# A graph layer with a mixture of experts on one core: z transposed by VectorE and transfers instead of TensorE, its rounding remainder taken on GpSimd

## The chip, the cores and the metric

The kernel runs on one core of one Trainium2 chip. The metric is the device time of one execution in microseconds. One execution was recorded by the hardware profiler; the rows below are from it.

## The reference

The input is x, 10000 nodes of 512 float32 values, with 2500 edges (src, dst). Three steps follow one another:

```python
z   = layernorm(x)
x1  = x + relu(segment_sum(norm[:, None] * (z @ W.T + b)[row], col))   # edges and one self loop for each node
xn  = layernorm(x1)
out = x1 + sum_e combine[:, e] * mlp_e(xn) + mean_j shared_mlp_j(xn)    # 16 experts of width 32, top 4; 2 shared
```

The kernel sums over edges ahead of the matrix product: for each node it forms z as the scaled, normalised x plus the sum gathered for the node, and multiplies that by W. All matrix products are float32 to nearly full accuracy: each operand is split into a rounded part (`hi`, type float32r) and the remainder (`lo`), and three products are added up.

## The kernel before, in words

The opening (about 200 us) sorts out the edges, writes the edge sums to a table in HBM and prepares the weights. Then 20 groups of 500 nodes (4 tiles of 125 partitions, j = 0 to 3) are worked through in a software pipeline. Nothing is scheduled by a tool: each engine has a program written out by hand, `first`, then `body(k, u)` once a group, and semaphores join them. Engines work in the order in which their program is written. The bodies 0 and 1 stand before a loop of four rounds of four bodies; the last two stand behind it.

In the body of group u, TensorE computes the expert layer of group u, the gnn product of group u+1 and the transposes of z of group u+2. Its order is: five groups of 12 matmuls `ffn1` (L1303; the turn of the logits, L1283, stands inside the third), `turn_comb` (L1342), `gnn` 0 (L1277), `spread_comb` 0 and 1 (L1354), `gnn` 1, `turn_z` 0 (L1246), `spread_comb` 2 and 3, `gnn` 2, `turn_z` 1, `gnn` 3, `turn_z` 2, `ffn2` 0 (L1321, L1330), `turn_z` 3, `ffn2` 1, `turn_xn` 0 and 1 (L1258), `ffn2` 2, `turn_xn` 2 and 3, `ffn2` 3.

How z of a group comes about:
- GpSimd `rows_for` (L486 to L490) clears `u_tile`, and `fetch` (L494) gathers the edge sums with four indirect transfers. `ln1` (L468 to L480, L505 to L509) turns VectorE's statistics into scale and bias; it ends with L509. `ln2` is the same for the second norm (it ends with L522).
- ScalarE `scale1` (L616) writes `z_tile`, once `ln1` is complete; VectorE `add_edges` (L930) adds the gathered sums.
- TensorE `turn_z` transposes a tile to PSUM; ScalarE `z_hi` (L631) writes the rounded part `zT_hi`, and VectorE `z_low` (L937) the remainder `zT_lo`. `gnn` reads both.

ScalarE's order in a body is: copy of the logits (L675), gelu of the shared experts, gelu 0, tanh, gelu 1, tanh (L644, L654), `scale1` of u+2, gelu 2, gelu 3, the copy of the turned combine weights (L691), `h_high` and `z_hi` in turn (L649, L631), `scale2` (L625) and `xn_hi` (L637) of u+1. The copy of L691 is followed on VectorE by the subtraction of L1082, and that one is what `spread_comb` 0 waits for:

```python
                if m == 0:
                    pe.wait_ge(h_lo_ok, 6 * g + 2)
```

VectorE `residual1` (L951, and statistics L956) adds the gnn result, `residual2` (L962) the expert result; `xn_low` is L943. SP's queue stores the finished group and then loads the group four further on.

## Time and profile before

| | |
|---|---|
| runs | 1013.67, 1014.27 and 1016.52 us; median 1014.27 |
| profiled execution | 1016.15 us; its span in the trace 1014.4 us |
| granted TensorE clock, mean over the span | 0.959 of full |
| busy share of the span | TensorE 93%, weight loads 76%, VectorE 66%, ScalarE 41%, GpSimd 35% |
| chain that ended last | TensorE 84%, GpSimd 7%, idle by the profile 4%, VectorE 3%, DMA 1% |
| bytes | HBM read 55.06 MB, written 25.60 MB |

The span is the time between the first and the last recorded instruction; the execution is some 2 us longer. PE is TensorE's matmuls, PEld its weight loads, DVE is VectorE, ACT is ScalarE, POOL is GpSimd, SPq is the queue on which SP issues transfers. A busy matmul row is longer than the distance to the next one, because matmuls are pipelined; the distances between starts tell the rate. The clock is given as a share of full, 1.00 being 2.4 GHz and 0.50 being 1.2 GHz.

### The profile page before, as it was taken

The page shows a single profiled execution, that of the slowest core. Times are in us where ns is not written, and L with a number is a line of the kernel's source. Part 1 is how long each engine was busy: PE and PEld are TensorE (multiplying, and loading weights), DVE is VectorE, ACT ScalarE, POOL GpSimd, SP SyncE. Part 2 cuts the span into 40 slices and gives each one's busy share as a digit, 9 for nine tenths or more (in the row PEclk, how much of TensorE's full clock was granted, in tenths as well). Part 3 has the DMA queues.
Part 4 walks back from the last instruction along what each step waited for, and adds up shares of the span by engine and source line. Part 5 has one row for each costly group of instructions (what it writes and reads, how often), then busy time and mean ns, then how long its engine had stood idle before and what let it go on. Part 6 is the DMA issues. An engine that isn't in the chain of part 4 may idle for free.

```text
span 1014.4 us, 14242 instructions
## 1 busy us (share of the span) xinstructions
PE 944.6 (93%) x4512; PEld 774.1 (76%) x4512; DVE 671.8 (66%) x1530; ACT 418.3 (41%) x697; POOL 358.9 (35%) x705
## 2 busy tenths in 40 slices
PE   6458388999999999999999999999999999999997
PEld 6347267788888888888888878888888888888885
DVE  6867757675866668576675766658566675766544
ACT  3353226444453434443343443444534344443331
POOL 8887753415143240522415133140422415231010
PEclk9577778999999999999999999999999999999999
DMA  6855230021130311303022030311303123010111
GB/s 162 181 147 129 81 92 10 8 84 49 42 91 3 88 47 45 91 1 89 14 77 78 13 92 5 85 50 41 90 2 90 29 62 89 1 49 1 41 41 41
DMA packets 47266, 61.61 MB, mean 61 GB/s; under 512 B 34867, under 2 KB 34867, under 8 KB 42192
## 3 DMA queue, kind: packets, MB, share of 16 engines
q1 hardware_dynamic: 21432, 51.23, 17.8%
q0 software_dynamic: 25760, 9.42, 4.5%
q8 instruction: 43, 0.70, 0.3%
q14 instruction: 31, 0.25, 0.1%
HBM read 55.06 MB, written 25.60 MB: 80 GB/s over the span
## 4 chain that ended last, share of the span: by engine, by line
PE 84%; POOL 7%; issue 4%; DVE 3%; DMA 1%; ACT 0%; POOLq 0%; DVEq 0%
PE ps L1303 27%; PE ps L1330 22%; PE ps L1277 21%; PE ps L1321 4%; PE ps L1258 3%; PE ps L1246 3%; PE ps L1354 2%; POOL x_tile L407 2%; POOL sums L436 1%; PE ps L1283 1%; POOL u_tile L494 1%; PE ps L1342 1%; DMA u_tile<-edge_sums,row_idx 1%; DVE z_tile L930 1%; POOL e_sc L420 0%
## 5 line engine op out<-in xcount | busy, mean ns | idle before, releaser
L468 POOL TENSOR_TENSOR sc<-st 125x4 f32<-125x4 f32 x40 | 10.6, 265 | 523.2 <-DVE st L956 441.3
L962 DVE TENSOR_TENSOR x_tile<-ps,x_tile 125x512 f32<-125x512 f32 x80 | 55.3, 691 | 126.8 <-PE ps L1330 126.8
L1330 PE MATMUL ps<-w_hi,h_hi 128*125 128x512 f32 x320 | 127.4, 398 | 0.0
L1330 PE MATMUL ps<-w_hi,h_lo 128*125 128x512 f32 x320 | 126.8, 396 | 0.0
L1330 PE MATMUL ps<-w_lo,h_hi 128*125 128x512 f32 x320 | 126.6, 396 | 0.0
L1303 PE MATMUL ps<-xT_hi,w_hi 128*128 128x500 f32 x400 | 112.9, 396 | 3.3 <-DVE x_tile L962 1.6
L494 POOL DMA_INDIRECT u_tile<-edge_sums,row_idx x80 | 103.2, 1290 | 35.5 <-issue 35.5
L1303 PE MATMUL ps<-xT_hi,w_lo 128*128 128x500 f32 x400 | 107.9, 391 | 0.0
L1303 PE MATMUL ps<-xT_lo,w_hi 128*128 128x500 f32 x400 | 107.5, 390 | 0.0
L649 ACT ACTIVATE h_hi<-hid 128x500 fp32r<-128x500 f32 x80 | 48.4, 624 | 131.7 <-DVE hid L968 131.7
L1277 PE MATMUL ps<-wg_hi,zT_hi 128*125 128x512 f32 x320 | 92.6, 412 | 1.3 <-DVE x_tile L951 1.3
L631 ACT ACTIVATE zT_hi<-ps 128x500 fp32r<-128x500 f32 x80 | 46.6, 583 | 112.9 <-PE ps L1246 112.8
L1277 PE MATMUL ps<-wg_hi,zT_lo 128*125 128x512 f32 x320 | 88.7, 400 | 0.0
L1303 PEld LDWEIGHTS ps<-xT_hi,w_hi 128*128 128x128 f32 x400 | 74.4, 191 | 18.4 <-DVE x_tile L962 2.0
L1277 PE MATMUL ps<-wg_lo,zT_hi 128*125 128x512 f32 x320 | 88.2, 398 | 0.0
L1303 PEld LDWEIGHTS ps<-xT_hi,w_lo 128*128 128x128 f32 x400 | 75.8, 189 | 15.8
L1303 PEld LDWEIGHTS ps<-xT_lo,w_hi 128*128 128x128 f32 x400 | 75.6, 189 | 15.7
L951 DVE SCALAR_TENSOR_TENSOR x_tile<-ps,x_tile 125x512 f32<-125x512 f32 x80 | 54.8, 685 | 43.8 <-PE ps L1277 43.8
L644 ACT ACTIVATE hid<-ps,b 128x500 f32<-128x500 f32 x80 | 53.9, 674 | 48.1 <-PE ps L1303 48.0
L1277 PEld LDWEIGHTS ps<-wg_hi,zT_lo 128*125 128x125 f32 x320 | 60.4, 189 | 15.5
L1330 PEld LDWEIGHTS ps<-w_hi,h_hi 128*125 128x125 f32 x320 | 59.6, 186 | 16.0 <-DVE h_lo L973 0.7
L1330 PEld LDWEIGHTS ps<-w_lo,h_hi 128*125 128x125 f32 x320 | 59.8, 187 | 15.7
(204 smaller groups left out, 1817.3 us busy)
## 6 DMA issues: line engine op xcount, KB each, us to landing
x_tile<-in_x SPq DMA_DIRECT2D x20, 896.0 KB
out<-x_tile SPq DMA_DIRECT2D x19, 896.0 KB
edge_sums<-sums SPq DMA_DIRECT2D x4, 672.0 KB
x_tile<-in_x SPq DMA_DIRECT2D x20, 104.0 KB
out<-x_tile SPq DMA_DIRECT2D x19, 104.0 KB
edge_sums<-sums SPq DMA_DIRECT2D x4, 448.0 KB
u_tile<-edge_sums,row_idx POOLq DMA_INDIRECT x80, 3.7
dst_bc<-in_dst SPq DMA_DIRECT2D x1, 1220.7 KB
```

The lines of the kernel that those rows point to most:

```text
L494: gp.indirect_dma_start(u_tile[0:P, j, :], None, table, bass.IndirectOffsetOnAxis(row_idx[0:P, j:j + 1], 0), bounds_check=table_end, oob_i ...
L631: sc.activation(zT_hi[:, j, :, :].rearrange("p c q -> p (c q)"), ps[:, TR[j % 2], 0:KC * P], ACT.Copy).then_inc(zT_hi_ok, 1)
L644: sc.activation(hid[:, m, :], ps[:, BANK[1 + m], 0:GN], ACT.Gelu, bias=b1[:, m:m + 1]).then_inc(act_done, 1)
L649: sc.activation(h_hi[:, m, :], hid[:, m, :], ACT.Copy).then_inc(h_hi_ok, 1)
L951: v.scalar_tensor_tensor(out=x_j, in0=ps[0:P, BANK[5 + j], :], scalar=0.0, in1=x_j, op0=ALU.max, op1=ALU.add).then_inc(x1_done, 1)
L962: v.tensor_tensor(x_j, ps[0:P, BANK[9 + j], :], x_j, ALU.add).then_inc(out_ready, 1)
L1246: op = t.transpose(ps[:, TR[j % 2], c * P:(c + 1) * P], z_tile[0:P, j, c * 128:(c + 1) * 128], ident[0:P, 0:P])
L1258: op = t.transpose(ps[:, TR[j % 2], c * P:(c + 1) * P], xn_tile[0:P, j, c * 128:(c + 1) * 128], ident[0:P, 0:P])
L1277: op = t.matmul(ps[0:P, BANK[5 + j], :], lhs[:, j, c, :], rhs[:, c, :], start=n == 0, stop=n == 3 * KC - 1)
L1303: op = t.matmul(ps[:, BANK[pos], 0:GN], lhs[:, c, m, :], rhs[:, c, :, :].rearrange("p j q -> p (j q)"), start=n == 0, stop=n == 3 * KC - 1)
L1321: t.matmul(ps[0:P, BANK[9 + j], :], lhs[:, MC, j * P:(j + 1) * P], rhs[:, MC, :], start=n == 0, stop=False)
L1330: op = t.matmul(ps[0:P, BANK[9 + j], :], lhs[:, m, j * P:(j + 1) * P], rhs[:, m, :], start=False, stop=m == MC - 1 and n == 2)
```

## The change

From group 2 on, `turn_z` and `z_hi`/`z_low` from PSUM fall away. VectorE transposes `z_tile` in blocks of 32x32 into a new tile `z_blocks` (`z_turn`). Sixteen transfers on SP's queue then move the blocks back into the space of `z_tile`, each from 32 partitions to 32 partitions with 4 runs of 512 bytes, so that z stands there transposed (the view `z_cols`). ScalarE rounds it from there into `zT_hi` (`z_high`, four times), and GpSimd subtracts (`z_rest`, four times) into `zT_lo`. The first two groups keep TensorE's transposes. `scale1`, which writes `z_tile`, now waits until `z_rest` of the group before is complete, and `gnn` waits for all four parts of `zT_lo`. The last 32 partitions of `z_tile` are cleared once.

The core of the diff:

```diff
+            def move_z(k, u):
+                g, _, _ = steps(k, u)
+                sp.wait_ge(z_blocked, J * (g - 1))
+                for a in range(4):
+                    for q in range(4):
+                        sp.dma_start(z_cols[32 * q:32 * (q + 1), :, a, :, :].rearrange("p c j r -> p c (j r)"),
+                                     z_blocks[32 * a:32 * (a + 1), :, :, :].rearrange("p (c q) j r -> p c q (j r)", q=4)[:, :, q, :]
+                                     ).then_inc(z_moved, 16)
...
             def body(k, u):
+                move_z(k, u + 2)
                 store(k, u)
                 load(k, u + XS)
...
+            def z_rest(k, u, c):
+                g, _, _ = steps(k, u)
+                pool.wait_ge(zT_hi_ok, J * g + c + 1)
+                if c == 0:
+                    pool.wait_ge(gnn_done, J * g)
+                hi = f32(zT_hi[:, :, c, :]).rearrange("p j (a r) -> p a j r", r=32)
+                gp.tensor_tensor(zT_lo[:, :, c, :].rearrange("p j (a r) -> p a j r", r=32), z_cols[:, c, :, :, :], hi,
+                                 ALU.subtract).then_inc(zT_lo_ok, 1)
...
                 ln1(k, u + 2)
                 ln2(k, u + 1)
+                for c in range(KC):
+                    z_rest(k, u + 2, c)
...
-                for j in range(J):
-                    after(act, z_turned, J * (g - 1) + j + 1)
+                if early:
+                    act.wait_ge(z_padded, 1)
+                else:
+                    act.wait_ge(zT_lo_ok, J * g)
...
+            def z_high(k, u, c):
+                g, _, _ = steps(k, u)
+                if c == 0:
+                    act.wait_ge(z_moved, 256 * (g - 1))
+                    act.wait_ge(gnn_done, J * g)
+                sc.activation(zT_hi[:, :, c, :].rearrange("p j (a r) -> p a j r", r=32), z_cols[:, c, :, :, :],
                               ACT.Copy).then_inc(zT_hi_ok, 1)
...
                     for j in range(J):
                         xn_hi(k, u + 1, j)
+                if more == 2:
+                    for c in range(KC):
+                        z_high(k, u + 2, c)
...
+            def z_turn(k, u):
+                g, _, _ = steps(k, u)
+                after(dve, z_moved, 256 * (g - 2))
+                for j in range(J):
+                    dve.wait_ge(z_ready, J * g + j + 1)
+                    v.transpose(z_blocks[:, :, j, :], z_tile[:, j, :].rearrange("p (b f) -> p b f", f=32)).then_inc(z_blocked, 1)
...
                     residual1(k, u + 1, 3)
                 if more == 2:
-                    z_low(k, u + 2, 2)
+                    z_turn(k, u + 2)
                 residual2(k, u, 0)
...
-                elif more:
-                    pe.wait_ge(zT_lo_ok, J * (g + 1) + j + 3)
+                else:
+                    after(pe, xT_lo_ok, J * (g - 1) + j + 3)
...
-                pe.wait_ge(zT_lo_ok, J * g + j + 1)
+                pe.wait_ge(zT_lo_ok, J * (g + 1) if steady else J * g + j + 1)
```

GpSimd's program between the end of `ln2` in body 0 and the start of `ln1` in body 1, before (`sc1`, `sc2` are the small tiles of scales of the two norms, `table_row` the row numbers of the table):

```order
L522 TENSOR_TENSOR sc2<-zero4,sc2 125x4
L486 COPY row_idx<-table_row 125x4
L487 MEMSET u_tile 125x2048
L490 TENSOR_TENSOR sc1<-dis,zero4 125x4
L494 DMA u_tile<-edge_sums,row_idx 125x512 x4
L468 TENSOR_TENSOR sc1<-st1 125x4
```

and the same place of the changed kernel, with its own line numbers:

```order
L538 TENSOR_TENSOR sc2<-zero4,sc2 125x4
L546 TENSOR_TENSOR zT_lo<-z_tile,zT_hi 128x4x4x32 x4
L502 COPY row_idx<-table_row 125x4
L503 MEMSET u_tile 125x2048
L506 TENSOR_TENSOR sc1<-dis,zero4 125x4
L510 DMA u_tile<-edge_sums,row_idx 125x512 x4
L484 TENSOR_TENSOR sc1<-st1 125x4
```

The four `z_rest` now stand between `ln2` and everything that GpSimd does for the next group.

ScalarE's program from `scale1` in body 0 to the copy of the logits in body 1, before (`ps` is PSUM):

```order
L691 ACTIVATE h_hi<-ps 48x500
L649 ACTIVATE h_hi<-hid 128x500 x2
L631 ACTIVATE zT_hi<-ps 128x500
L649 ACTIVATE h_hi<-hid 128x500 x2
L631 ACTIVATE zT_hi<-ps 128x500 x3
L625 ACTIVATE xn_tile<-x_tile1,sc2 125x512 x4
L637 ACTIVATE xT_hi<-ps 128x4x125 x4
L675 ACTIVATE logits_f<-ps 128x500
```

and of the changed kernel:

```order
L648 ACTIVATE z_tile<-x_tile2,sc1 125x512 x4
L684 ACTIVATE hid<-ps,b1 128x500 x2
L731 ACTIVATE h_hi<-ps 48x500
L689 ACTIVATE h_hi<-hid 128x500 x4
L657 ACTIVATE xn_tile<-x_tile1,sc2 125x512 x4
L677 ACTIVATE xT_hi<-ps 128x4x125 x4
L671 ACTIVATE zT_hi<-z_tile 128x4x4x32 x4
L715 ACTIVATE logits_f<-ps 128x500
```

The four copies to `zT_hi` moved from among the `h_high` to the end of the body, behind `xn_hi` and ahead of the next body's logits.

## Rows read from the trace of the kernel before

**Rows 1.** The page: busy time of each engine; granted clock in 40 slices.
```profile
PE 944.6 (93%) x4512; PEld 774.1 (76%) x4512; DVE 671.8 (66%) x1530; ACT 418.3 (41%) x697; POOL 358.9 (35%) x705
...
PEclk9577778999999999999999999999999999999999
```

**Rows 2.** Busy time by engine in one stretch, then granted clock, DMA share, GB/s.
```profile
200.00:1000.00 800.00, 796.45 (x3831) 651.70 (x3830) 531.48 (x1237) 335.91 (x567) 224.91 (x534) 1.00 0.18 50
```

**Rows 3.** The chain that ended last, one body: start us, us, what.
```profile
544.13 0.85 PE ps L1258 x8
...
548.25 5.65 PE ps L1303 x25
...
565.45 0.45 PE ps L1354 x2
...
575.61 0.43 PE ps L1246 x4
...
587.12 0.85 PE ps L1258 x8
```

**Rows 4.** Timeline of GpSimd: start us, us, instruction, idle before it and its releaser.
```profile
538.29 1.80 POOL L487 MEMSET u_tile<- 125x2048 f32 x1
...
545.90 1.27 POOL L494 DMA_INDIRECT u_tile<-edge_sums,row_idx  x1 [0.30 <-issue]
551.45 0.20 POOL L468 TENSOR_TENSOR sc<-st 125x4 f32<-125x4 f32 x1 [4.28 <-DVE st L923]
...
555.02 0.20 POOL L509 TENSOR_TENSOR sc<-s_node,sc 125x4 f32<-125x4 f32 x1 [0.17 <-POOL sc L507]
...
581.55 0.18 POOL L486 COPY row_idx<-table_row 125x4 uint32 x1 [0.34 <-issue]
```

**Rows 5.** Timelines of ScalarE and VectorE, from the second `xn_hi` pair to `spread_comb` 0.
```profile
544.60 1.07 ACT L637 ACTIVATE xT_hi<-ps 128x500 fp32r<-128x500 f32 x2 [2.46 <-PE ps L1258]
...
558.22 2.92 ACT L616 ACTIVATE z_tile<-x_tile,sc 125x512 f32<-125x512 f32 x4
561.05 0.66 ACT L644 ACTIVATE hid<-ps,b 128x500 f32<-128x500 f32 x1
...
562.95 0.57 ACT L691 ACTIVATE h_hi<-ps 48x500 fp32r<-48x500 f32 x1
...
563.55 0.67 DVE L1082 TENSOR_TENSOR h_hi<-ps,h_hi 16x500 fp32r<-16x500 f32 x1 [0.21 <-ACT h_hi L691]
```

**Rows 6.** Timelines of VectorE (`residual1` 3) and of ScalarE (`scale2`).
```profile
576.09 0.68 DVE L951 SCALAR_TENSOR_TENSOR x_tile<-ps,x_tile 125x512 f32<-125x512 f32 x1
576.80 0.69 DVE L956 BATCH_NORM_STATS2 st<-x_tile 125x6 f32<-125x512 f32 x1
...
581.24 2.93 ACT L625 ACTIVATE xn_tile<-x_tile,sc 125x512 f32<-125x512 f32 x4 [0.92 <-POOL sc L522]
```

**Rows 7.** Groups by line and shape: busy us, mean ns, idle before, releaser.
```profile
L937 DVE TENSOR_TENSOR zT_lo<-ps,zT_hi 128x500 fp32r<-128x500 f32 x8 | 5.3, 664 | 0.7 <-ACT zT_hi L631 0.7
...
L631 ACT ACTIVATE zT_hi<-ps 128x500 fp32r<-128x500 f32 x8 | 4.7, 583 | 10.6 <-PE ps L1246 10.6
...
L402 POOL CAST expert_of<-expert_f 128x512 fp32r<-128x512 f32 x1 | 0.7, 655 | 0.1
```

**Rows 8.** Timeline of SP's queue; last, the weight loads' time from issue to landing.
```profile
53.59 2.94 SPq L304 DMA_DIRECT2D edge_sums<-sums  x4
...
549.17 0.86 SPq L317 DMA_DIRECT2D out<-x_tile  x2
...
DMA to landing us min/median/max: 3.4/5.5/8.6
```

**Rows 9.** The opening: timeline of TensorE, then two stretches as in rows 2.
```profile
55.87 0.76 PE L1199 MATMUL ps<-e_hi,same 125*125 125x512 f32 x1 [3.10 <-DVE low_rows L821]
...
56.00:61.00 5.00, 5.00 (x12) 3.90 (x13) 4.96 (x11) 1.64 (x4) 4.03 (x6) 0.50 1.00 297
62.00:65.00 3.00, 3.00 (x15) 2.40 (x14) 0.03 (x1) 3.00 (x5) 2.39 (x3) 1.00 0.26 40
```

More of the change, by code:

```diff
@@ L177, in gnn_moe @@
         z_tile = sb("z_tile", [128, J, D])
-        zT_hi, zT_lo = sb("zT_hi", [128, J, KC, P], F32R), sb("zT_lo", [128, J, KC, P], F32R)
+        zT_hi, zT_lo = sb("zT_hi", [128, J, KC, 128], F32R), sb("zT_lo", [128, J, KC, 128], F32R)
+        z_blocks = sb("z_blocks", [128, D // 32, J, 32])
+        z_cols = z_tile[:, :, :].rearrange("p j d -> p (j d)").rearrange("p (c a j r) -> p c a j r", a=4, j=J, r=32)
         xn_tile = sb("xn_tile", [128, J, D])
@@ L216, in gnn_moe @@
         z_scaled, z_ready, z_turned = sem("z_scaled"), sem("z_ready"), sem("z_turned")
+        z_padded, z_blocked, z_moved = sem("z_padded"), sem("z_blocked"), sem("z_moved")
         zT_hi_ok, zT_lo_ok = sem("zT_hi_ok"), sem("zT_lo_ok")
@@ L355, in _ @@
             for u in range(G - XS, G - 1):
+                if u + 2 < G:
+                    move_z(0, u + 2)
                 store(0, u)
@@ L608, in _, with scale1 @@
             wg_high(3)
-            def scale1(k, u):
+            def scale1(k, u, early=False):
                 g, slot, _ = steps(k, u)
                 act.wait_ge(ln1_done, LN1 * (g + 1))
+                if early:
+                    act.wait_ge(z_padded, 1)
+                else:
+                    act.wait_ge(zT_lo_ok, J * g)
                 for j in range(J):
-                    after(act, z_turned, J * (g - 1) + j + 1)
+                    if early:
+                        after(act, z_turned, J * (g - 1) + j + 1)
                     sc.activation(z_tile[0:P, j, :], x_tile[slot][0:P, j, :], ACT.Identity,
@@ L656, in first @@
             def first():
-                scale1(0, 0)
+                scale1(0, 0, early=True)
                 for j in range(J):
                     z_hi(0, 0, j)
-                scale1(0, 1)
+                scale1(0, 1, early=True)
                 for j in range(J):
@@ L693, in body @@
                 h_high(k, u, 1)
-                if more == 2:
-                    z_hi(k, u + 2, 0)
                 h_high(k, u, 2)
                 h_high(k, u, 3)
-                if more == 2:
-                    z_hi(k, u + 2, 1)
-                if more == 2:
-                    z_hi(k, u + 2, 2)
-                    z_hi(k, u + 2, 3)
                 if more:
@@ L882, in _ @@
             dve.wait_ge(prior_rows, 4 * (NS - 1))
+            v.memset(z_tile[96:128, :, :], 0.0).then_inc(z_padded, 1)
             v.memset(lg[0:P, :, E:E + TOP], LOWEST).then_inc(main_free, 1)
@@ L1089, in body @@
                     residual1(k, u + 1, 1)
-                if more == 2:
-                    z_low(k, u + 2, 0)
                 h_low(k, u, 0)
@@ L1097, in body @@
                     residual1(k, u + 1, 2)
-                if more == 2:
-                    z_low(k, u + 2, 1)
                 h_low(k, u, 2)
@@ L1104, in body @@
                 if more == 2:
-                    z_low(k, u + 2, 2)
+                    z_turn(k, u + 2)
                 residual2(k, u, 0)
-                if more == 2:
-                    z_low(k, u + 2, 3)
                 residual2(k, u, 1)
@@ L1248, in turn_z, with turn_xn @@
                 op.then_inc(z_turned, 1)
-            def turn_xn(k, u, j, more):
+            def turn_xn(k, u, j):
                 g, _, _ = steps(k, u)
@@ L1276, in gnn @@
                     for c in range(KC):
-                        op = t.matmul(ps[0:P, BANK[5 + j], :], lhs[:, j, c, :], rhs[:, c, :], start=n == 0, stop=n == 3 * KC - 1)
+                        op = t.matmul(ps[0:P, BANK[5 + j], :], lhs[:, j, c, 0:P], rhs[:, c, :], start=n == 0, stop=n == 3 * KC - 1)
                         n += 1
@@ L1367, in first @@
                 gnn(0, 1, 1, steady=False)
+                pe.wait_ge(zT_lo_ok, 2 * J)
                 for j in range(J):
-                    turn_xn(0, 0, j, True)
+                    turn_xn(0, 0, j)
             def body(k, u, more=2):
@@ L1382, in body @@
                     gnn(k, u + 1, 1)
-                if more == 2:
-                    turn_z(k, u + 2, 0)
                 early = not more
@@ L1395, in body @@
                     gnn(k, u + 1, 2)
-                if more == 2:
-                    turn_z(k, u + 2, 1)
-                if more:
                     gnn(k, u + 1, 3)
-                if more == 2:
-                    turn_z(k, u + 2, 2)
                 if early:
@@ L1405, in body @@
                     ffn2(k, u, 0, more)
-                if more == 2:
-                    turn_z(k, u + 2, 3)
                 if early:
@@ L1412, in body @@
                 if more:
-                    turn_xn(k, u + 1, 0, more == 2)
-                    turn_xn(k, u + 1, 1, more == 2)
+                    turn_xn(k, u + 1, 0)
+                    turn_xn(k, u + 1, 1)
                 ffn2(k, u, 2, more)
                 if more:
-                    turn_xn(k, u + 1, 2, more == 2)
-                    turn_xn(k, u + 1, 3, more == 2)
+                    turn_xn(k, u + 1, 2)
+                    turn_xn(k, u + 1, 3)
                 ffn2(k, u, 3, more)
```

8 lines of the change are left out of this document (4 added, 4 removed).

## The prediction

> **What bounds the kernel now.** I read the page first: TensorE is busy 93% of the span, and its granted clock is nine tenths or more in every slice from the eighth on [rows 1]. Between 200 and 1000 us it is busy 796 of 800 us at granted clock 1.00, that is at 2.4 GHz [rows 2]. Then the chain that ended last, over one body of the loop: nothing but TensorE pieces, one behind the other. The pair of transposes `turn_xn` 2 and 3 starts at 544.13 and again at 587.12, so one body takes 42.99 us [rows 3]. Whatever leaves TensorE's queue is gained, until something else arrives late; and what arrives late is found on the other engines' queues, which run in the order in which they are written. So I read next, for one body, the timelines of GpSimd [rows 4], ScalarE and VectorE [rows 5, 6].
>
> **What is removed from TensorE.** Four pieces `turn_z` of 0.43 us in each body with a z two groups ahead (bodies 0 to 17) [rows 3]: 4 x 0.432 x 18 = 31.1 us. The profiled execution took 1016.15 us, so with nothing late it would take 985.0 us, and a body 42.99 - 1.73 = 41.26 us. That is the best case, not the forecast.
>
> **What now hangs in a ring.** The order of GpSimd puts `z_rest` of group u+2 behind `ln2` and ahead of the next body's `rows_for`, `fetch` and `ln1`. `z_rest` waits for ScalarE's `z_high`, which waits for sixteen transfers, which wait for four VectorE transposes, which stand behind `residual1` 3. And `ln1`, queued behind it all, is what ScalarE's `scale1` waits for; behind `scale1` stand gelu 2, gelu 3 and the copy of the turned combine weights, without which TensorE can't run `spread_comb` 0. I count from t = 0, the start of `spread_comb` 0 (565.45 before), round to the next one.
>
> - The last gnn group ends at 575.61 before; without the two `turn_z` ahead of it, t = 9.3 [rows 3].
> - VectorE reaches `residual1` 3 by about 9.6 (two `z_low` of some 0.6 us are gone from its queue ahead of it). It and the statistics take 0.68 + 0.69, ending 1.4 us after the start [rows 6]: 11.0.
> - Four 32x32-block transposes of 128x512. No row of before has one. Nearest is VectorE's subtraction of 128x500, 664 ns [rows 7]; I take 0.65 each, below 0.58 (ScalarE's copy of 128x500 [rows 7]), above 1.3 (twice). End: 13.6. The removed `z_low` rows took as much, so VectorE's load is unchanged.
> - Sixteen transfers of 32 partitions x 4 runs of 512 B, 1 MB in all, on SP's queue. SP takes 0.43 us an issue with two in a row, and 0.73 us where four with runs of 2 KB follow one another [rows 8]. I take 0.45, since each carries only 128 runs: the last starts 0.1 + 15 x 0.45 = 6.85 us later. From issue to landing the shortest small weight load took 3.4 us [rows 8]. Landed: 13.6 + 6.85 + 3.4, or 23.9. Bounds: at 21.5 they no longer matter, since ScalarE is busy with `xn_hi` until then (`turn_xn` 2, 3 ends at 20.8, the last copy 0.7 later [rows 3, 5]); at 0.73 us an issue they land at 28.1.
> - First `z_high`, 0.6 us by its PSUM twin of 583 ns [rows 7], and hand-over: 24.6. The other three run ahead of GpSimd.
> - Four `z_rest`, two-input subtractions of 128x512 on GpSimd. The nearest row is its one-input cast of 128x512, 655 ns [rows 7]. With two inputs I take twice its work over 0.1 us of fixed part: 1.2 us each; below 0.66, above 1.75 (three times the work). With hand-over: 29.5.
> - `rows_for` and `fetch`: 0.34 idle ahead of the copy, 0.13 from its start to the clearing of `u_tile`, then 8.88 from there to the end of the fourth gather: 9.4 [rows 4]. 38.9. In the trace before, this block stood right behind `ln2`, from 581.55 on, in time in which GpSimd now waits.
> - `ln1`: 551.45 to 555.22, 3.8 us, and 0.2 of start [rows 4]: 42.9.
> - `scale1` four times 0.7 us, two gelus of 0.67, the copy of 0.57, VectorE's subtraction of 0.67 [rows 5], less what overlaps: 5.3. Next `spread_comb` 0 at 48.2.
>
> TensorE alone would be there at 41.26. So it idles some 7 us in each of bodies 1 to 17 (the first `ln1` behind a `z_rest` is in body 1, the last `scale1` in body 17).
>
> On the subtraction, the Trainium skill (GPSIMD Engine Reference, Performance versus the Vector engine) gives about 2.6 cycles per element for a two-input operation at 1.2 GHz, hence an estimate of 1.1 us for 512 elements; "use DVE for elementwise" is its rule, and it speaks against this move. With 1.1 in the place of 1.2 the ring would be 0.4 us shorter and the sum 7 us less. No two-input row of this width is in the trace before.
>
> **The clock.** The idle time comes in one piece. In the opening stretch TensorE stood idle for 3.10 us until 55.87; from there it ran at granted clock 0.50 (1.2 GHz) from 56 to 61 us, twelve 512-column matmuls at 0.43 us from start to start, against 0.23 at full clock from 62 us on [rows 9]. So behind each 7 us gap I expect the same: 12 x 0.195 = 2.3 us lost over `spread_comb` and the gnn group 1. This stretch lies inside the ring, ahead of `residual1` 3, where VectorE has 0.3 us to spare: the ring grows by 2.1 to 50.3 us.
>
> **The sum.** 985.0 + 17 x (50.3 - 41.26) = 985.0 + 153.7 = 1138.7 us, for an execution like the profiled one. The median of the runs, 1014.27, is 1.9 lower, so 1137.
>
> **Edits that cost nothing.** The pad rows cleared once; `turn_xn` 0 and 1 no longer waiting for `z_low` (TensorE has no idle time at them now); `turn_xn` 0 now comes 1.7 us earlier, while `scale2`, which started at 581.24 [rows 6], comes 1.2 earlier with `residual1` 3: its first tile is ready 0.3 us ahead. If that cover were gone, each tenth late would cost 1.8 us in all. `z_high`, ahead of the logits' copy on ScalarE, ends at 26.4; the next body starts at 24.1 and turns the logits 5.65 later [rows 3], at 29.7, for which the copy must start by 29.1: hidden up to a landing at 26.6. SP's store of the finished group stands behind the transfers, whose issuing ends at 20.8, before the group is finished at 24.8.
>
> **Rivals.**
> 1. *Same ring, but the clock stays up* behind the gaps. For it: the bodies' matmuls keep TensorE busier than the work ahead of that gap in the opening did. Against it: [rows 9], with a gap half as long. 985.0 + 17 x (48.2 - 41.26) = 1103 us. Chance 0.15.
> 2. *The transfers are dearer*: an issue costs 0.73 us, as in the four of 2.94 us [rows 8]. They land at 28.1, the logits' copy is late too, and the ring is 54.5 us: 985 + 17 x 13.2 = 1210 us. For it: these have runs in two dimensions, like the four; against it, fewer of them. Chance 0.13.
> 3. *Low ends together*: landing hidden behind `xn_hi` at 21.5 and `z_rest` at 0.66 each take 4.6 us out of the ring: 45.7, 1060 us. Chance 0.08.
> 4. *The other side: the ring is shorter than the body*, the transposes' time is gained and the result is 985 to 1000 us. It decides where the next `spread_comb` 0 is ready by t = 42.99; by 41.26 all is gained. With both low ends and no fall of the clock it is ready at 43.6. It needs 5.2 us out of my terms, of which the 18.7 us from `rows_for` to `spread_comb` are read directly in this trace. For it: only that GpSimd is busy 35% of the span [rows 1], which an order of waits makes meaningless. Chance 0.03.
>
> The forecast itself, a ring of 48 to 53 us: 0.61. **How the numbers follow.** 1137 is the likeliest case. The range takes in rival 1, `z_rest` at 1.75 (1175) and most of rival 2, and leaves out the low ends together and the dearest transfers: 1080 to 1200. A difference of 0.3% is about what a measurement of this kernel can tell from none. Faster is only rival 4, same a sliver beside it: 0.03, 0.01, slower 0.96.
>
> **What the profile after would show.** Right: a body of about 50 us; `scale1` released by GpSimd's last `ln1` row; one TensorE idle stretch of 6 to 7 us before `spread_comb` 0, waiting for VectorE's subtraction behind ScalarE; granted clock below 1.00 in every slice; GpSimd waiting for `z_high` behind `ln2`; `gnn` 0 never waiting for `z_rest`. Wrong: if `rows_for` ran before `z_rest` in time, if TensorE waited at `turn_xn` or `turn_comb`, if the transposes took over 1.3 us each so that `residual2` and `xn_low` come late, or if the transfers landed before `xn_hi` ends. The prediction falls if the ring is not what TensorE waits for.

## The result and the profile after

| | before | changed |
|---|---|---|
| median of the runs | 1015.10 us (4 runs on the same chip, 1013.67 to 1016.52) | 1174.16 us (4 runs, 1171.58 to 1175.98) |
| ratio to before | | 1.1574, 95% interval 1.1551 to 1.1598 |
| span of the profiled execution | 1014.4 us | 1172.4 us |
| granted clock, mean | 0.959 | 0.914 |

The change costs 159 us, 15.7%. 1137 us was predicted, in a range of 1080 to 1200. The page of the changed kernel, against [rows 1]:

```profile
PE 956.9 (82%) x4224; PEld 770.0 (66%) x4224; DVE 686.0 (59%) x1531; ACT 415.5 (35%) x697; POOL 449.9 (38%) x777
PEclk9978789898989889898989899898989889898999
POOL 29%; issue 27%; PE 18%; DVE 14%; ACT 7%; DMA 2%; SPq 2%; POOLq 1%; ACTq 0%; DVEq 0%
```

TensorE was busy 93% of a shorter span and is now busy 82% of a longer one: it has fewer matmuls (4224 for 4512), and the kernel takes longer. The granted clock, which was nine tenths or more nearly everywhere, stands at eight tenths in 16 of the 33 slices from the eighth on. The chain that ended last was TensorE for 84% of its length; now GpSimd has the largest share. No engine is busy as much as TensorE, and TensorE idles: a ring of waits bounds the kernel, not an engine.

The ring stands in any one body. These are the windows of the body from 545.8 to 597.8, cut at its events: up to the end of the slow clock, the steady part, the part in which GpSimd works, and the gap at the end. Columns: length, then busy time of TensorE, weight loads, VectorE, ScalarE, GpSimd (with instruction counts), granted clock, DMA share, GB/s.

```profile
545.80:552.00 6.20, 6.18 (x17) 4.92 (x18) 2.88 (x5) 1.20 (x2) 0.00 (x0) 0.59 0.00 0
552.00:572.00 20.00, 20.00 (x96) 16.04 (x95) 14.03 (x23) 6.16 (x10) 3.02 (x12) 1.00 0.24 46
572.00:587.40 15.40, 15.40 (x74) 12.82 (x73) 9.58 (x35) 6.34 (x12) 11.09 (x11) 1.00 0.55 149
587.40:597.80 10.40, 2.50 (x11) 1.65 (x9) 3.54 (x6) 4.52 (x7) 4.27 (x13) 0.71 0.06 12
```

In the last window TensorE is busy 2.50 us of 10.40, and in the first the clock is 0.59: it idles, and then runs slowly. Before, no stretch of the steady part looked so [rows 2, 3]. Now the chain of the ring itself, each engine's timeline at the place in question (start, duration, engine, operation, idle time before it and what ended it). TensorE on both sides of the gap, `spread_comb` 0 being L1392:

```profile
588.79 1.10 PE L1315 MATMUL ps<-wg_lo,zT_hi 128*125 128x512 f32 x4
597.82 1.20 PE L1392 MATMUL ps<-h_hi,expert_of 128*128 128x500 f32 x2 [7.92 <-DVE h_hi L1126]
598.82 1.91 PE L1315 MATMUL ps<-wg_hi,zT_hi 128*125 128x512 f32 x4
```

VectorE's transposes, and the sixteen transfers on SP's queue:

```profile
559.17 2.47 DVE L982 STREAM_TRANSPOSE z_blocks<-z_tile 128x512 f32<-128x512 f32 x4
561.68 10.68 SPq L329 DMA_DIRECT2D z_tile<-z_blocks  x16
```

ScalarE, from the last `xn_hi` (L677) on, and GpSimd:

```profile
568.96 1.07 ACT L677 ACTIVATE xT_hi<-ps 128x500 fp32r<-128x500 f32 x2 [2.08 <-PE ps L1296]
573.86 2.19 ACT L671 ACTIVATE zT_hi<-z_tile 128x512 fp32r<-128x512 f32 x4 [3.82 <-DMA z_tile<-z_blocks]
574.56 5.05 POOL L546 TENSOR_TENSOR zT_lo<-z_tile,zT_hi 128x512 fp32r<-128x512 f32 x4 [11.60 <-ACT zT_hi L671]
579.55 0.20 POOL L502 COPY row_idx<-table_row 125x4 uint32 x1
587.33 1.28 POOL L510 DMA_INDIRECT u_tile<-edge_sums,row_idx  x1 [0.30 <-issue]
588.64 0.22 POOL L484 TENSOR_TENSOR sc<-st 125x4 f32<-125x4 f32 x1
592.22 0.20 POOL L525 TENSOR_TENSOR sc<-s_node,sc 125x4 f32<-125x4 f32 x1 [0.17 <-POOL sc L523]
```

And back over ScalarE and VectorE to TensorE:

```profile
592.53 2.93 ACT L648 ACTIVATE z_tile<-x_tile,sc 125x512 f32<-125x512 f32 x4 [9.12 <-POOL sc L525]
596.49 0.57 ACT L731 ACTIVATE h_hi<-ps 48x500 fp32r<-48x500 f32 x1
597.09 0.67 DVE L1126 TENSOR_TENSOR h_hi<-ps,h_hi 16x500 fp32r<-16x500 f32 x1 [0.84 <-ACT h_hi L731]
```

Each piece starts where the one before it ends. GpSimd waits 11.60 us for `z_high`, and only then comes the block from `rows_for` to `ln1`, which in the trace before ran in exactly such a time [rows 4]; ScalarE's `scale1`, which waited for nothing before [rows 5], now waits 9.12 us for the last row of `ln1`.

Summed over the whole trace, the same waits are the top groups (the last number but for the releaser is idle time):

```profile
L546 POOL TENSOR_TENSOR zT_lo<-z_tile,zT_hi 128x512 fp32r<-128x512 f32 x72 | 90.7, 1294 | 215.6 <-ACT zT_hi L671 215.6
L1392 PE MATMUL ps<-h_hi,expert_of 128*128 128x500 f32 x80 | 35.4, 528 | 133.9 <-DVE h_hi L1126 133.1
L648 ACT ACTIVATE z_tile<-x_tile,sc 125x512 f32<-125x512 f32 x80 | 58.6, 802 | 167.1 <-POOL sc L525 167.1
```

Nearly all of TensorE's 133.9 us at `spread_comb` are the 17 gaps ahead of `spread_comb` 0, of 7.7 us in the mean (4.60 to 10.38). The steps between the 20 `spread_comb` 0 are 48.97 us for the first, 50.71 to 54.75 for the next sixteen, then 43.65 and 40.37, in which no ring is left.

### The profile page after: what moved, and what is told of

Its sections match the earlier page's. It is cut to its first block, busy times and chain, and to the rows that moved or that the text cites. A ratio compares the mean times of both kernels' runs of the same rounds, so it can differ in the third digit from the quotient of the medians.

```text
span 1172.4 us, 14082 instructions
## 1 busy us (share of the span) xinstructions
PE 956.9 (82%) x4224; PEld 770.0 (66%) x4224; DVE 686.0 (59%) x1531; ACT 415.5 (35%) x697; POOL 449.9 (38%) x777
## 4 chain that ended last, share of the span: by engine, by line
POOL 29%; issue 27%; PE 18%; DVE 14%; ACT 7%; DMA 2%; SPq 2%; POOLq 1%; ACTq 0%; DVEq 0%
PE ps L1315 8%; POOL u_tile L510 8%; POOL zT_lo L546 5%; PE ps L1341 4%; ACT z_tile L648 3%; DVE h_lo L1017 3%; POOL sc L496 3%; DVE x_tile L995 3%; PE ps L1368 3%; POOL u_tile L503 3%; PE ps L1392 2%; DVE st L1000 2%; DVE hid L1012 2%; ACT hid L684 2%; SPq L329 2%
## 5 line engine op out<-in xcount | busy, mean ns | idle before, releaser
L546 POOL TENSOR_TENSOR zT_lo<-z_tile,zT_hi 128x512 fp32r<-128x512 f32 x72 | 90.7, 1294 | 215.6 <-ACT zT_hi L671 215.6
L1392 PE MATMUL ps<-h_hi,expert_of 128*128 128x500 f32 x80 | 35.4, 528 | 133.9 <-DVE h_hi L1126 133.1
L967 DVE SCALAR_TENSOR_TENSOR z_tile<-u_tile,sc,z_tile 125x512 f32<-125x512 f32 x80 | 56.9, 750 | 136.0 <-ACT z_tile L648 127.4
L648 ACT ACTIVATE z_tile<-x_tile,sc 125x512 f32<-125x512 f32 x80 | 58.6, 802 | 167.1 <-POOL sc L525 167.1
L1392 PEld LDWEIGHTS ps<-h_hi,expert_of 128*128 128x128 f32 x80 | 17.0, 240 | 144.9 <-DVE h_hi L1126 115.0
L657 ACT ACTIVATE xn_tile<-x_tile,sc 125x512 f32<-125x512 f32 x80 | 58.7, 805 | 139.1 <-POOL sc L538 139.1
L1315 PE MATMUL ps<-wg_hi,zT_hi 128*125 128x512 f32 x320 | 105.6, 459 | 1.3 <-DVE x_tile L995 1.3
L1315 PE MATMUL ps<-wg_hi,zT_lo 128*125 128x512 f32 x320 | 102.0, 447 | 0.0
L1315 PE MATMUL ps<-wg_lo,zT_hi 128*125 128x512 f32 x320 | 91.5, 409 | 0.0
```

The lines of the kernel that those rows point to most:

```text
L546: gp.tensor_tensor(zT_lo[:, :, c, :].rearrange("p j (a r) -> p a j r", r=32), z_cols[:, c, :, :, :], hi, ALU.subtract).then_inc(zT_lo_ok, 1)
L648: sc.activation(z_tile[0:P, j, :], x_tile[slot][0:P, j, :], ACT.Identity, bias=sc1[0:P, 11, j:j + 1], scale=sc1[0:P, 9, j:j + 1]).then_inc ...
L657: sc.activation(xn_tile[0:P, j, :], x_tile[slot][0:P, j, :], ACT.Identity, bias=sc2[0:P, 11, j:j + 1], scale=sc2[0:P, 9, j:j + 1]).then_in ...
L967: v.scalar_tensor_tensor(out=z_tile[0:P, j, :], in0=u_tile[0:P, j, :], scalar=sc1[0:P, 12, j:j + 1], in1=z_tile[0:P, j, :], op0=ALU.mult, ...
L1315: op = t.matmul(ps[0:P, BANK[5 + j], :], lhs[:, j, c, 0:P], rhs[:, c, :], start=n == 0, stop=n == 3 * KC - 1)
L1392: t.matmul(ps[:, SPREAD[m % 2], 0:GN], expert_of[:, m, :], h_hi[:, MC, :], start=True, stop=True).then_inc(spread, 1)
```

## The experiments

All were timed beside the kernel before on the same chip, whose median was 1013.9 to 1014.5 us. The theory is that of the prediction: transposes, transfers, `z_high`, `z_rest`, `rows_for`, `fetch`, `ln1`, `scale1` and `spread_comb` hang in one ring. Its rivals were that TensorE waits for something else, that that work off the ring costs the time by contention, and other sizes of its terms.

### The same work in another order: `z_rest` out of the ring

GpSimd's `z_rest` goes behind `ln1` of the next body, so that `rows_for` no longer stands behind it.

```diff
                 ln1(k, u + 2)
+                if u:
+                    for c in range(KC):
+                        z_rest(k, u + 1, c)
                 ln2(k, u + 1)
-                for c in range(KC):
-                    z_rest(k, u + 2, c)
...
```

> Everything of the change is kept; only GpSimd's order differs: the remainder z_rest of a group moves into the next body, behind rows_for, fetch and ln1. Theory of the ring (the time comes from z_rest standing ahead of rows_for, fetch and ln1): landing at 25.6 us after spread_comb 0, statistics of the next group at 27.4, ln1 done at 31.4, z_rest done at 36.5, scale1 to spread_comb 0 another 5.3, so 41.8 us against 41.3 of TensorE's own work. A body of 41.3 to 42.5 us, 985 to 1010 us in all, and no fall of the clock. Rival (the transposes on VectorE and the transfers themselves, or their traffic, cost the time): still above 1100 us.

Measured: 1046.6 us (1042.34 to 1048.67), ratio 1.0312 (1.0277 to 1.0347). With the same instructions on the same engines, the order alone takes away 128 of the 159 us: the ring is shown. But the expected 985 to 1010 did not come; the steps of the ring's bodies are 43.3 to 45.4 us, but for the first of 42.0 and three of 48. What stands in their way is seen on VectorE while GpSimd works on `z_rest` (568.27 to 573.76). GpSimd's row, then four rows of VectorE beside it, three of its gate chain (L1037 to L1050) and the remainder L1123 in its midst:

```profile
568.27 5.49 POOL L546 TENSOR_TENSOR zT_lo<-z_tile,zT_hi 128x512 fp32r<-128x512 f32 x4
568.38 1.26 DVE L1037 TENSOR_TENSOR gt<-lg,gs 125x64 f32<-125x64 f32 x1
569.69 1.65 DVE L1123 TENSOR_TENSOR h_lo<-hid,h_hi 64x500 fp32r<-64x500 f32 x1
571.38 1.17 DVE L1046 TENSOR_SCALAR gt<-gt 125x64 f32<-125x64 f32 x1
573.17 0.66 DVE L1050 SCALAR_TENSOR_TENSOR gt<-gt 125x64 f32<-125x64 f32 x1
```

The subtraction L1037 takes 0.22 us in the trace before (there L990), and the one-operand L1046 0.20 (there L999); here they take 1.26 and 1.17. Four instructions lose about 3.4 us together, and TensorE waits for the end of that chain:

```profile
577.28 0.65 PE L1383 MATMUL ps<-ident,comb 125*128 125x125 f32 x4 [1.90 <-DVE comb L1079]
```

The Trainium skill (SBUF — State Buffer, Who interferes with whom) says that VectorE and GpSimd share a pair of ports under an exclusive lock: a VectorE instruction with both inputs in SBUF contends with a GpSimd instruction that reads SBUF, not with one that only writes it, and a VectorE instruction in a two-port mode contends with GpSimd whatever it does. The stretched rows agree. The next two experiments price this by itself.

### The remainder on VectorE, and dummy work on GpSimd

`z_rest` moves to VectorE, behind the statistics of the next body; the transposes and the transfers stay.

```diff
                 ln2(k, u + 1)
-                for c in range(KC):
-                    z_rest(k, u + 2, c)
...
+                v.tensor_tensor(zT_lo[:, :, c, :].rearrange("p j (a r) -> p a j r", r=32), z_cols[:, c, :, :, :], hi,
+                                ALU.subtract).then_inc(zT_lo_ok, 1)
...
                     stats1(k, u + 2)
+                if more and u:
+                    for c in range(KC):
+                        z_rest(k, u + 1, c)
                 gate_probs(k, u)
```

> The transposes and transfers are kept, the remainder goes back to VectorE, in the next body behind the statistics (4 x 0.67 us in a wait of 3.1 us). Theory of the ring: GpSimd's queue is free again, everything is done by 36.6 us after spread_comb 0, and TensorE's own work of 41.3 us a body bounds the kernel: 985 to 1000 us. Rival (transposes and transfers are what costs): above 1100 us. If the two parts of the change share the loss, something between, 1030 to 1100.

Measured: 1010.12 us (1007.82 to 1011.11), ratio 0.9952 (0.9936 to 0.9968). That is between the forecast and its middle rival, and 0.5% faster than before: transposes on VectorE and transfers cost nothing by themselves. Fifteen of the steps are 41.5 to 41.7 us, 0.3 above the 41.26 worked out for a TensorE that waits for nothing. Three are not, 47.89, 47.14 and 48.30, each where TensorE's program turns its loop. They are the miss against the expected 985 to 1000, and are taken up below.

To that kernel, GpSimd work is added that nobody waits for, at the place where `z_rest` stood in the order before: four subtractions of constant tiles, or four clearings of about the same length.

```diff
                 ln1(k, u + 2)
+                if u:
+                    for c in range(KC):
+                        after(pool, spared, KC * (XS * k + u - 1) + c)
+                        gp.tensor_tensor(spare[:, 0:512], f32(w1_hi[:, 0, 0:4, :]).rearrange("p m q -> p (m q)"), f32(wg_hi[:, 0, :]), ALU.subtract).then_inc(spared, 1)
                 ln2(k, u + 1)
...
```

> The kernel with the remainder on VectorE (1010 us), and on GpSimd, where the remainder stood in the run at 1046 us, four two-input subtractions of 128x512 of constants into a tile that nobody reads. No data hangs on them. Theory (GpSimd and VectorE take turns when both read two tensors in SBUF): VectorE's gate chain grows by 2 to 3 us, TensorE waits 1.3 to 1.9 us for it in each body and loses clock behind it: 1035 to 1050 us. Rival (the time of that run came from z's remainder being late): 1008 to 1013 us.

Measured: 1036.76 us (1035.13 to 1038.85), ratio 1.0230 (1.0212 to 1.0248): 26.6 us more than without them, for work that gives nothing to anyone. Most of the steps are 43.2 us in the place of 41.6. GpSimd's row and the stretched rows of VectorE beside it, and TensorE behind them:

```profile
524.72 5.41 POOL L571 TENSOR_TENSOR spare<-w_hi,wg_hi 128x512 f32<-128x512 f32 x4
524.91 1.18 DVE L1060 SCALAR_TENSOR_TENSOR gt<-gt 125x64 f32<-125x64 f32 x1
526.60 0.87 DVE L1068 SCALAR_TENSOR_TENSOR gt<-gt,gs 125x64 f32<-125x64 f32 x1
527.99 0.82 DVE L1074 TENSOR_SCALAR gt<-gt 125x64 f32<-125x64 f32 x1
529.43 0.79 DVE L1078 SCALAR_TENSOR_TENSOR gt<-gt 125x64 f32<-125x64 f32 x1
531.39 0.65 PE L1396 MATMUL ps<-ident,comb 125*128 125x125 f32 x4 [1.27 <-DVE comb L1089]
```

The other form, an addition of 4 elements and a clearing of 128x1408 that only writes:

```diff
+                        gp.tensor_tensor(tiny[0:P, :], zero4[0:P, :], zero4[0:P, :], ALU.add).then_inc(spared, 1)
+                        gp.memset(spare[:, :], 0.0).then_inc(spared, 1)
...
```

> As the run before, but the four subtractions are four clearings of 128x1408 (about 1.25 us each, write only) with a subtraction of 4 elements ahead of each. Theory (two readers take turns): VectorE's operations on two SBUF inputs are undisturbed, 1008 to 1016 us. Rival (any GpSimd operation of that length holds VectorE up): 1035 to 1050 us.

Measured: 1010.47 us (1005.45 to 1011.99), ratio 0.9962 (0.9946 to 0.9979), the same as without. GpSimd works just as long at the same place (four clearings of 1.27 to 1.28 us) and costs nothing. So the loss is one of GpSimd's reads, not of its being busy: beside the clearings the instructions with two SBUF inputs take 0.22 us as ever (L1080, L1083). One line did stretch, in most bodies (L1076, a one-operand TENSOR_SCALAR, median 1.27 us in 20, against 0.18). That 1.1 us has no price here, because it is less than the 1.5 us or so by which the chain was early: beside the subtractions, four stretched rows lost 2.8 us and TensorE waited for 1.27 of them. The stretch agrees with what the page says of a two-port mode; that this instruction runs in one is not shown.

### Sizes of the ring's terms

Half of the subtraction: two of the four `z_rest` shrink to four elements, so half of `zT_lo` is not computed.

```diff
+                if c >= 2:
+                    gp.tensor_tensor(zT_lo[:, 0, c, 0:4], z_cols[:, c, 0, 0, 0:4], f32(zT_hi[:, 0, c, 0:4]),
+                                     ALU.subtract).then_inc(zT_lo_ok, 1)
+                    return
```

> Two of the four subtractions z_rest are cut to 4 elements, so half of zT_lo is not computed. Theory of the ring: every microsecond out of it is a microsecond off each of bodies 1 to 17. 2 x (1.25 - 0.1) = 2.3 us less a body, 17 x 2.3 = 39 us: 1135 us (1125 to 1145). Rival (the remainder is hidden, the transfers or the next group's statistics are waited for): 1170 to 1176.

Measured: 1137.74 us (1135.13 to 1140.67), ratio 1.1224 (1.1190 to 1.1257). 36.4 us gained over 17 bodies are 2.14 us a body. Two `z_rest` out of four are 2.5 us, and the two small ones in their place take 0.36. GpSimd's rows in one body:

```profile
606.77 2.56 POOL L550 TENSOR_TENSOR zT_lo<-z_tile,zT_hi 128x512 fp32r<-128x512 f32 x2 [11.16 <-ACT zT_hi L675]
609.27 0.37 POOL L546 TENSOR_TENSOR zT_lo<-z_tile,zT_hi 128x4 fp32r<-128x4 f32 x2
```

Half of the transfers: the loop over `a` runs to 2 in the place of 4, eight transfers are issued, and half of z is not moved.

```diff
-                for a in range(4):
+                for a in range(2):
...
-                    act.wait_ge(z_moved, 256 * (g - 1))
+                    act.wait_ge(z_moved, 128 * (g - 1))
...
```

> Only 8 of the 16 transfers are made, so half of z stays where it was. Their issue takes 8 x 0.67 = 5.3 us less. Theory of the ring: the transfers are in it only as far as they end later than xn_hi on ScalarE, which is 3.8 us: 17 x 3.8 = 65 us less, 1109 us (1100 to 1120). If the whole 5.3 us came off it would be 1084. Rival (the transfers are hidden): 1170 to 1176.

Measured: 1101.84 us (1099.89 to 1104.06), ratio 1.0863 (1.0836 to 1.0890). 72.3 us, or 4.3 a body. From the end of the transposes to `z_high` it is now 8.29 us in the mean against 12.59: eight issues less are 5.4 us, and the last 1.1 of them go nowhere, because then ScalarE is still busy with `xn_hi` (that cover was the prediction's bound for a landing at 21.5).

Half of each transfer: sixteen transfers as ever, each with 2 runs of 512 B a partition in the place of 4; half of z is not moved.

```diff
-                        sp.dma_start(z_cols[32 * q:32 * (q + 1), :, a, :, :].rearrange("p c j r -> p c (j r)"),
-                                     z_blocks[32 * a:32 * (a + 1), :, :, :].rearrange("p (c q) j r -> p c q (j r)", q=4)[:, :, q, :]
+                        sp.dma_start(z_cols[32 * q:32 * (q + 1), 0:2, a, :, :].rearrange("p c j r -> p c (j r)"),
+                                     z_blocks[32 * a:32 * (a + 1), :, :, :].rearrange("p (c q) j r -> p c q (j r)", q=4)[:, 0:2, q, :]
```

> The sixteen transfers stay sixteen, but each carries 2 runs of 512 bytes a partition in the place of 4: half of the bytes, and half of z (the feature blocks 2 and 3) is not moved. Where the sixteen transfers' 12.6 us in the ring is a price of each issue on SP's queue, whatever it carries, the issues stay 0.6 to 0.67 us apart and the time 1165 to 1176 us, as the changed kernel's 1174. Rival: the price is that of the runs or bytes, so half of them gives what half of the transfers gave: rows of about 0.33 us, a ring of 48 us, 1100 to 1112 us. Between them, about 1135 to 1150, a fixed part of 0.3 to 0.4 us an issue and the rest by runs.

Measured: 1171.63 us (1169.83 to 1174.19), ratio 1.1561 (1.1534 to 1.1589): next to nothing is gained. The rows of the transfers by their source line (shortest, median and longest issue in ns), and from issue to landing (the last line of the view), in the changed kernel:

```profile
L329 SPq DMA_DIRECT2D z_tile<-z_blocks x288: 592/601/1957, 193.1 to 1094.6; - x144
DMA to landing us min/median/max: 2.0/2.1/4.4
```

and with half of the bytes:

```profile
L329 SPq DMA_DIRECT2D z_tile<-z_blocks x288: 592/597/1805, 192.5 to 1090.4; - x144
DMA to landing us min/median/max: 1.8/1.9/4.1
```

An issue takes 0.60 us whether it carries 64 or 32 KB, so the transfers' part of the ring is sixteen issues in a row and one landing. Half of the bytes is worth the 0.2 us by which the landing is earlier.

### The clock

TensorE's gap is filled with matmuls whose result nobody reads, ahead of `spread_comb` 0 and in every body but the first. If the clock fell because of the gap, it should stay up.

```diff
-                if m == 0:
-                    pe.wait_ge(h_lo_ok, 6 * g + 2)
...
+                if m == 0:
+                    if u:
+                        for _ in range(24):
+                            t.matmul(ps[:, SPREAD[0], :], w1_hi[:, 0, 0, :], wg_hi[:, 0, :], start=True, stop=True)
+                    pe.wait_ge(h_lo_ok, 6 * g + 2)
```

> The changed kernel with 24 matmuls more on TensorE (unused operands, 0.22 us each) in the idle time ahead of spread_comb 0 in all bodies but each first of four; nothing else is touched. Theory of the clock: they keep the granted clock up, spread_comb 0 and 1 and the gnn group 1 take 3.3 us instead of 5.8 behind them, and the ring is 2.4 us shorter: 17 bodies less 1, about 16 x 2.4 = 38 us less, 1136 us (1128 to 1145). Rival (the slow stretch is not in the ring, since VectorE's queue bounds it): 1165 to 1176.

Measured: two runs at 1164.81 and 1166.44 us, two at 1181.27 and 1181.77, median 1173.86; ratio 1.1612 (1.1557 to 1.1667). Inconclusive as a time; only one of the two shorter executions was traced, and what parts the two pairs is open. The trace shows that the filling was too short. A gap of 2.06 us was left, and behind it TensorE ran slowly again for some 3 us:

```profile
585.13 5.63 PE L1393 MATMUL ps<-wg_hi,w_hi 128*128 128x512 f32 x24
592.83 0.72 PE L1395 MATMUL ps<-h_hi,expert_of 128*128 128x500 f32 x2 [2.06 <-DVE h_hi L1126]
593.38 1.43 PE L1315 MATMUL ps<-wg_hi,zT_hi 128*125 128x512 f32 x4
594.61 1.91 PE L1315 MATMUL ps<-wg_hi,zT_lo 128*125 128x512 f32 x4
```

So with 36 of them:

> The changed kernel with 36 matmuls in place of the 24 ahead of spread_comb 0, which leave TensorE almost no idle time there (36 x 0.216 = 7.8 us of 8.3). With 24, some 2 us of idle time were left, and the clock still fell for about 3 us, later than without them. Theory of the clock: now it stays up, gnn 1 takes 2.8 instead of 4.6 us, the pair ahead of it 0.45 instead of 1.2, and the steps are 49.6 instead of 52.0 us: 17 x 2.4 = 40 us less, 1134 us (1125 to 1150). Rival (the clock falls all the same, or the ring is bound by VectorE there): 1160 to 1180.

Measured: 1165.95 us (1163.79 to 1166.45), ratio 1.1490 (1.1468 to 1.1512), not 1134. The clock did stay up. The windows around one `spread_comb` 0 (at 587.08), columns as above:

```profile
580.00:590.00 10.00, 10.00 (x44) 7.86 (x43) 6.09 (x9) 5.38 (x9) 1.27 (x4) 1.00 0.01 2
590.00:600.00 10.00, 10.00 (x44) 7.96 (x43) 9.22 (x16) 1.57 (x3) 1.36 (x8) 1.00 0.00 1
```

and the timelines of TensorE and VectorE there:

```profile
578.73 8.35 PE L1393 MATMUL ps<-wg_hi,w_hi 128*128 128x512 f32 x36
587.08 0.73 PE L1395 MATMUL ps<-h_hi,expert_of 128*128 128x500 f32 x2
598.17 2.47 DVE L982 STREAM_TRANSPOSE z_blocks<-z_tile 128x512 f32<-128x512 f32 x4
```

The first matmul of the gnn group starts the transposes' path at full clock: they begin 11.09 us behind `spread_comb` 0, not 13.35. That part came out to the tenth. The miss in the time has two sources, both in the starts of `spread_comb` 0. The filling stands also in the last two bodies, which had no gap: their steps were 43.65 and 40.37 us and are 52.62 and 46.95, 15.6 us of pure cost. And over the 17 bodies of the ring the steps sum up to 864.7 us against 889.0: 24.3 us gained, 1.4 a body, where 1.9 came from the transposes' earlier start and about 0.4 were lost again at the landings (13.0 us against 12.6 from the transposes' end to `z_high`). Why those were later is open. The clock's share of the 159 us is therefore 24 us by the steps and 32 by the start of the transposes alone (17 x 1.9).

### The loop turn of TensorE

Three steps of the kernel with the remainder on VectorE are 6 us too long. TensorE's rows at the first of them; ahead of it its sequencer's branch at the end of the round took 3.9 us:

```profile
414.11 0.40 PE L1378 MATMUL ps<-w_lo,h_hi 128*125 128x512 f32 x1
418.07 2.04 PE L1351 MATMUL ps<-xT_hi,w_hi 128*128 128x500 f32 x4 [3.56 <-issue]
```

and the clock behind it:

```profile
418.00:423.00 5.00, 4.93 (x12) 4.00 (x13) 4.88 (x8) 2.19 (x4) 2.31 (x5) 0.50 0.67 213
```

The last thing that TensorE could have waited for there, VectorE's L1013, ended at 415.25, 2.8 us ahead of the matmul; the profile names the issue itself. The gaps are 3.56, 3.82 and 4.04 us, and in the 5 us behind them the clock is 0.50, 0.66 and 0.50. In the trace before, the branches take 3.43 to 4.74 us too, but the gaps are 0.08 to 1.55. One idea was that the new transfers, under way at that time, delay the fetch of instructions. So the transposes were put earlier on VectorE, with which the transfers end well ahead of the turn:

```diff
+                if more == 2:
+                    z_turn(k, u + 2)
                 if more and u:
                     residual1(k, u + 1, 0)
...
-                if more == 2:
-                    z_turn(k, u + 2)
                 residual2(k, u, 0)
```

> The kernel with the remainder on VectorE (1010 us), and the four block transposes moved ahead of residual1 0 in VectorE's queue, so that the sixteen transfers end some 6 us before the body does instead of 2 us behind it. Theory on what was left there: at each of the four turns of the loop TensorE stands idle 3.6 to 4.0 us and then runs 5 us at half clock, because the code of the next round is fetched while the transfers are under way; before the change the turn cost 0.3 to 1.6 us. With the transfers gone by then: 4 x 4.5 = 18 us less, and some 0.3 us a body more since VectorE reaches residual1 3 later: 992 to 1002 us. Rival (the turn is slow for another reason): 1010 to 1018 us.

Measured: 1021.42 us (1015.05 to 1022.55), ratio 1.0073 (1.0050 to 1.0095). Two turns still have gaps of 3.97 and 3.94 us, with no such transfer under way; the third has a branch of 0.24 us and no gap. The idea falls. It also costs: VectorE has 2.5 us less ahead of `weigh` (L1019), for which TensorE's matmuls and weight loads at `spread_comb` wait 24.6 us in all in the place of 2.8, and the steps are 42.2 us.

Then without the loops, all bodies written out:

```diff
-            with eng.Fori(0, (G - 4) // XS) as k:
+            for k in range((G - 4) // XS):
```

> The kernel with the remainder on VectorE (1010 us), its loop of four rounds written out flat on every engine, so that no branch is left. Its steps from spread_comb 0 to spread_comb 0 are 41.55 us but for three of 47.1 to 48.3 us, those with a taken branch on TensorE. Theory (a taken branch costs TensorE 3.6 to 4.0 us of idle time and some 2.5 us of slow clock behind it): 3 x 6.2 = 18.7 us less, 991 us (988 to 996). Rival (new code has to be fetched anyway, and straight code waits as long): 1005 to 1015 us.

Measured: 990.83 us (990.14 to 991.44), ratio 0.9768 (0.9753 to 0.9784). The same on the kernel before:

> The kernel before the change, written out flat in the same way. Its three steps with a branch are 44.8, 43.5 and 43.3 us against 42.99: 2.6 us in all. Theory: 1011 to 1013 us, hardly to be told from before, so that the gain of the flat version is specific to the changed kernels, whose branch costs more. Rival: flat code costs or gains by itself, more than 5 us away from 1014.

Measured: 1012.49 us (1011.28 to 1012.89), ratio 0.9979 (0.9971 to 0.9988). The loops cost 19.3 us in the one and 2.0 in the other, and the kernel with transposes on VectorE, transfers, the remainder on VectorE and no loops beats both kernels of this study, by 2.3% and 15.6%. Its trace is TensorE at full rate:

```profile
200.00:950.00 750.00, 749.25 (x3462) 608.10 (x3462) 559.14 (x1267) 324.60 (x554) 257.39 (x535) 1.00 0.30 77
```

The Trainium skill (Runtime: NRT & Kernel Launch, Instruction fetch mechanics) states that a taken branch whose target isn't held forces a fetch before execution goes on, and that kernels prefer full unrolling. The four-microsecond branches agree. Why the first matmuls behind the branch come up to 3.4 us later still in these kernels, and not in the one before, no run shows. Two traces narrow it. With 24 filling matmuls the three taken branches take 0.21 to 0.24 us and TensorE doesn't idle, though the ring's transfers are as before; with 36 they take 3.4 to 4.1 us, and the matmuls stop for only 0.4 to 1.1 us from start to start, where the changed kernel has 3.6 to 4.2. So the transfers alone don't make the gap, and matmuls added elsewhere in the round can take it away.

## Why the prediction was right

The mechanism was that of the forecast. Its terms, against the mean of the 17 bodies of the ring (smallest and largest in brackets), each taken between the starts and ends of the rows shown above:

| term of the ring | predicted, us | measured, us |
|---|---|---|
| `spread_comb` 0 to the transposes, with the clock's 2.1 | 13.1 | 12.94 (10.97 to 13.62) |
| four transposes | 2.6 | 2.47 |
| end of the transposes to `z_high` | 10.3 | 12.59 (11.78 to 14.79) |
| first `z_high` and hand-over | 0.7 | 0.71 |
| four `z_rest` | 4.9 | 5.04 |
| `rows_for`, `fetch`, `ln1`, hand-overs | 13.4 | 13.24 (12.55 to 15.89) |
| `scale1` to the next `spread_comb` 0 | 5.3 | 5.30 |
| sum | 50.3 | 52.29 |

985.0 + 17 x (52.29 - 41.26) = 1172.5 us, and the profiled execution took 1174.14. Of the 37 us between the forecast and the median, 34 are the ring's 2.0 us a body; 1.9 more are what the forecast took off for the median, which here is no lower than the profiled execution, and the rest stands in the step behind the last body of the ring, 43.65 us where 41.26 was counted.

- **The mis-sized term is the transfers.** "I take 0.45" an issue was the step that failed. Predicted were 0.1 + 15 x 0.45 + 3.4 = 10.25 us; in the body shown, sixteen issues take 10.68 us, 0.67 each, and the last, issued 0.6 ahead of that end, lands 2.1 us later. The issues were 3.3 us dearer and the landing 1.3 cheaper, so two errors partly cancel, which is luck. The reason given for the low value, that each carries only 128 runs, is what the experiment with half of the runs refutes: the price doesn't depend on them. The row of the four transfers at 0.73 us [rows 8] was the nearer one. In every second body some issues take longer, one of them up to 1.96 us, which makes up the rest of the mean. Rival 2 named this mechanism and only its size (0.73 with a landing of 3.4) was too large; the ring that it gave, 54.5, was reached in one body of 17.
- **The clock.** Predicted 2.1 us a body inside the ring. Mean start of the transposes 12.94 us, and 11.07 with the gap filled: 1.9. Rival 1, a clock that stays up, is false: 0.59 in the window behind the gap.
- **`z_rest`** was bounded between 0.66 and 1.75 us and taken at 1.2. The row says 1.29 for one, with starts 1.25 apart. The 1.1 us worked out from the Trainium skill (GPSIMD Engine Reference, Performance versus the Vector engine) is 15% low here, and its rule to use VectorE for elementwise work was right, as the experiment with the remainder on VectorE shows. Halving it gave 2.14 us a body.
- **The rivals 3 and 4** needed landings hidden behind `xn_hi` and short subtractions. `xn_hi` ends at 570.03 and the data are there at 573.86, 3.8 us later.
- **What was to be seen in the profile after**: a body of about 50 us, `scale1` released by the last row of `ln1`, one gap ahead of `spread_comb` 0, of 6 to 7 us (it is 7.7 in the mean), GpSimd waiting for `z_high` behind `ln2`, all are there. The clock shows below nine tenths in 16 of 33 slices; a slice is 29 us long and a body 52, so every second one holds a gap, and "below 1.00 in every slice" asked too much. In the steady part TensorE doesn't wait for `zT_lo`.
- **What the prediction did not see**: the gaps of 3.2 to 3.8 us at TensorE's three loop turns. Their idle time costs nothing here, since TensorE has the ring's gap to spare. But in the same three bodies the end of the transposes to `z_high` takes 14.79, 14.07 and 14.65 us, against 13.16 at most in the other fourteen, about 2 us of the ring in each; with 24 filling matmuls, where the branches are quick, these three take 11.8. Whether the slow branch is what holds the transfers up was not tested. And in two bodies of the ring GpSimd's fourth gather comes 2.9 us late for no reason that the profile names, which puts 15.9 and 15.6 us in the place of 12.9 between `z_rest` and `scale1`:

```profile
530.88 1.27 POOL L510 DMA_INDIRECT u_tile<-edge_sums,row_idx  x1 [0.30 <-issue]
535.35 1.27 POOL L510 DMA_INDIRECT u_tile<-edge_sums,row_idx  x1 [3.20 <-issue]
```

Last, "985 with nothing late" is near for a kernel without loops (990.8) and not for one with them (1010.1).

Contention of GpSimd with VectorE, 26.6 us where `z_rest` or its likeness stands beside the gate chain, is not in the changed kernel's time: there `z_rest` runs at 574.56 to 579.61, and the ring's terms leave no room for it.

## What to carry to other kernels

When work moves to an engine with idle time, look at what stands behind it in that engine's order, and follow the waits round until they close: an engine busy 35% of the span can still set the length of every body. Price a string of small transfers by the issues on its queue, not by its bytes, and take the dearer row when two rows disagree. Before GpSimd gets an instruction that reads SBUF, see which VectorE instructions with two SBUF inputs will stand beside it.
